# Layer-2 self-attention: queries and values kept zero-padded to 128 rows and columns

## The chip, the core and the metric

The kernel runs on one core of a Trainium2 chip. A time is the device time of one execution in microseconds. Before the change it is 7122.54 us, the median of three runs (7117.57 to 7132.04).

## The reference

The program is a perceiver of four layers; each layer adds a cross-attention, a second block and a feed-forward block to a state x of 4 x 256 tokens with 256 features. The change touches the second block of layer 2, a causal self-attention with 16 heads of 64 features and a rotation of queries and keys by position. It computes

```
proj = x @ W_in.T + b_in                      # x here is the layer norm of the state
q, k, v = proj split in three, each (4, 16 heads, 256 tokens, 64)
q, k = _rope(q, sin, cos), _rope(k, sin, cos)
att = einsum('bhqd,bhkd->bhqk', q, k) / sqrt(64)
att = softmax(where(tril, att, -inf))
y = einsum('bhqk,bhkd->bhqd', att, v)
return y @ W_out.T + b_out
```

## The kernel before

`l2_attn` (from L1651) loads its weights beside a layer norm, then runs a short phase named `w` in which VectorE makes bfloat16 copies of the identity and of the causal mask, scales a bias and adds the output bias to the state. Every phase ends with a barrier of all engines. Then it goes through the four batches, and each has three phases.

The first phase makes queries, keys and values. In 16 steps (L1687 and L1695) TensorE projects 128 features, that is two heads, of queries (steps 0 to 7) or keys (8 to 15) for 256 tokens, ScalarE adds the bias into one of three `raw` buffers, TensorE multiplies by the rotation `turn`, and VectorE does three operations: times cos (L1719), times sin (L1721), and the sum (L1725). The sum goes into `qk`, which holds two heads on the 128 partitions, 64 each. Then four value products follow (L1699), to which VectorE adds a bias (L1728).

The second phase is `attend`, a helper that the expert block of the same layer (`l2_ffn`, 32 heads a batch, rows of L1833 and L1840) also uses. Its order is written out by hand in a loop over heads: in pass i TensorE issues the scores of head i, the transposes of head i - 3 (L1583) and the products of probabilities and values of head i - 5. Three banks hold scores and three hold transposed probabilities. VectorE takes the negative row maxima (L1601), a reciprocal (L1606), the scaling (L1609) and the copy out of each pair of heads (L1614); ScalarE takes the exponentials (L1635) and the copy of the transposes (L1643).

`score` (L1735) multiplies the 64 rows of one head's queries, as the stationary operand, with the 64 rows of its keys. They are at partition 0 for even heads and at 64 for odd ones. The first block of queries needs 128 columns of keys and the second needs 256. After each, a bfloat16 product of the identity with the causal mask (L1737) adds the mask. Only that product and the transposes use all 128 rows and all 128 columns of the array. `weigh` (L1743, L1745) has 128 rows of tokens and 64 stationary columns, and writes to partitions 0 to 63 for even heads and 64 to 127 for odd ones.

The third phase multiplies by `W_out` (L1755) and adds to the state.

The trace writes a float32 product as two records of TensorE, each with its own weight load, and writes rows*columns of the stationary operand ahead of the shape: 64*128 is 64 rows and 128 columns.

Of the kernel before, what the change touches and what calls it, by code (L numbers as in the profile page):

```python
# [11 lines left out]
ALU = mybir.AluOpType  # L12
# [3 lines left out]
P = 128  # L16
B, T, C = 4, 256, 256
# [6 lines left out]
BANK = 512  # L24
H, D = 16, 16
# [67 lines left out]
def ktiles(ap):  # L93

    return ap.rearrange("(k p) n -> p k n", p=P)
# [1550 lines left out]
def l2_attn(core):  # L1646

    nc, d, ps = core.nc, core.dram, core.ps
    HD = 64
    M = H * HD // P  # L1650
    with ExitStack() as c:  # L1651
        sb = core.allocator(c)
        w_in, w_out = sb([P, CT, 3 * H * HD]), sb([P, M, C])
        b_qk, b_v, b_out = sb([P, 2 * M]), sb([P, H * HD]), sb([P, C])
        cos, sin, turn = sb([P, T]), sb([P, T]), sb([P, P])
        causal_wide, causal, identb = sb([P, P]), sb([P, P], BF16), sb([P, P], BF16)
        xb = sb([P, CT, T])
        raw, t2 = sb([P, 3, T]), sb([P, 2, T])
        qk, v, o = sb([P, 2 * M, T]), sb([P, 2, H * HD]), sb([P, M, T])
        layer_norm(core, core.x, core.xn, core.xnT, loads=[  # L1660
            (w_in[:, :, :], ktiles(d["L2_attn_W_in"])), (w_out[:, :, :], ktiles(d["L2_attn_W_out"])),
            (b_qk[:, :], d["L2_attn_b_qk"]), (b_v[:, :], d["L2_attn_b_v"]), (b_out[:, :], d["L2_attn_b_out"]),
            (cos[:, :], d["c_cos64"]), (sin[:, :], d["c_sin64"]), (turn[:, :], d["c_turn64"]),
            (causal_wide[:, :], d["c_causal"])])
        with phase(core, "w") as (block, w):
            @block.vector
            def _(dve):
                nc.vector.tensor_copy(identb[:, :], core.ident[:, :])
                nc.vector.tensor_copy(causal[:, :], causal_wide[:, :])

                nc.vector.tensor_scalar(b_qk[:, 0:M], b_qk[:, 0:M], HD ** -0.5, None, ALU.mult)
                for t in range(TT):
                    nc.vector.tensor_tensor(core.x[:, t, :], core.x[:, t, :], b_out[:, :], ALU.add)
        for b in range(B):
            with phase(core, "sliced", "product", "raw_done", "turned", "rot_done", "sum_done", "v_product",
                       "cos_done") as (block, sliced, product, raw_done, turned, rot_done, sum_done, v_product, cos_done):
                vt = [(t, n) for t in range(2) for n in range(2)]

                @block.tensor
                def _(pe):  # L1680
                    pe.wait_ge(sliced, 1)
                    for i in range(2 * M + 1):
                        if i < 2 * M:
                            if i >= 2:
                                pe.wait_ge(raw_done, i - 1)
                            for k in range(CT):
                                mm = nc.tensor.matmul(ps[:, i % 2, 0:T], w_in[:, k, i * P:(i + 1) * P], xb[:, k, :],  # L1687
                                                      start=k == 0, stop=k == CT - 1)
                            mm.then_inc(product, 1)
                        if i >= 1:  # L1690
                            j = i - 1
                            pe.wait_ge(raw_done, j + 1)
                            if j >= 2:
                                pe.wait_ge(rot_done, j - 1)
                            nc.tensor.matmul(ps[:, 2 + j % 2, 0:T], turn[:, :], raw[:, j % 3, :], start=True,  # L1695
                                             stop=True).then_inc(turned, 1)
                    for j, (t, n) in enumerate(vt):
                        for k in range(CT):
                            mm = nc.tensor.matmul(ps[:, 4 + j, :], xb[:, k, t * P:(t + 1) * P],  # L1699
                                                  w_in[:, k, 2 * M * P + n * BANK:2 * M * P + (n + 1) * BANK],  # L1700
                                                  start=k == 0, stop=k == CT - 1)
                        mm.then_inc(v_product, 1)

                @block.scalar
                def _(act):
                    for i in range(2 * M):
                        act.wait_ge(product, i + 1)
                        if i >= 3:
                            act.wait_ge(turned, i - 2)
                            act.wait_ge(sum_done, i - 2)  # L1710
                        nc.scalar.activation(raw[:, i % 3, :], ps[:, i % 2, 0:T], ACT.Identity, bias=b_qk[:, i:i + 1],
                                             scale=HD ** -0.5 if i < M else 1.0).then_inc(raw_done, 1)

                @block.vector
                def _(dve):
                    nc.vector.tensor_copy(xb[:, :, :], core.xnT[:, :, bass.ds(b * T, T)]).then_inc(sliced, 1)
                    for i in range(2 * M):
                        dve.wait_ge(raw_done, i + 1)
                        nc.vector.tensor_tensor(qk[:, i, :], raw[:, i % 3, :], cos[:, :], ALU.mult).then_inc(cos_done, 1)  # L1719
                        dve.wait_ge(turned, i + 1)  # L1720
                        nc.vector.tensor_tensor(t2[:, i % 2, :], ps[:, 2 + i % 2, 0:T], sin[:, :],  # L1721
                                                ALU.mult).then_inc(rot_done, 1)
                        dve.wait_ge(rot_done, i + 1)
                        dve.wait_ge(cos_done, i + 1)
                        nc.vector.tensor_tensor(qk[:, i, :], qk[:, i, :], t2[:, i % 2, :], ALU.add).then_inc(sum_done, 1)  # L1725
                    for j, (t, n) in enumerate(vt):
                        dve.wait_ge(v_product, j + 1)
                        nc.vector.tensor_tensor(v[:, t, n * BANK:(n + 1) * BANK], ps[:, 4 + j, :],  # L1728
                                                b_v[:, n * BANK:(n + 1) * BANK], ALU.add)

            def score(h, bank):

                base, m = HD * (h % 2), h // 2
                for tile, a, w in ((0, 0, P), (1, P, 2 * P)):
                    nc.tensor.matmul(bank[:, a:a + w], qk[base:base + HD, m, tile * P:(tile + 1) * P],  # L1735
                                     qk[base:base + HD, M + m, 0:w], start=True, stop=False, skip_group_check=True)
                    mm = nc.tensor.matmul(bank[:, a + w - P:a + w], identb[:, :], causal[:, :], start=False,  # L1737
                                          stop=True, skip_group_check=True)
                return mm

            def weigh(h, probs, out):
                base = HD * (h % 2)
                nc.tensor.matmul(out[base:base + HD, 0:T], v[:, 0, h * HD:(h + 1) * HD], probs[:, 0:T], start=True,  # L1743
                                 stop=False, skip_group_check=True)
                return nc.tensor.matmul(out[base:base + HD, P:T], v[:, 1, h * HD:(h + 1) * HD], probs[:, T:T + P],  # L1745
                                        start=False, stop=True, skip_group_check=True)

            attend(core, H, [(0, P), (P, 2 * P)], score, [(0, 0), (P, P), (2 * P, 2 * P)], weigh, 2,
                   lambda g: o[:, g, :])
            with phase(core, "ready") as (block, ready):  # L1750
                @block.tensor
                def _(pe):
                    for t in range(2):
                        for m in range(M):
                            mm = nc.tensor.matmul(ps[:, t, 0:C], o[:, m, t * P:(t + 1) * P], w_out[:, m, :],  # L1755
                                                  start=m == 0, stop=m == M - 1)
                        mm.then_inc(ready, 1)

                @block.vector
                def _(dve):  # L1760
                    for t in range(2):
                        dve.wait_ge(ready, t + 1)
                        x = core.x[:, bass.ds(2 * b + t, 1), :]
                        nc.vector.tensor_tensor(x, ps[:, t:t + 1, 0:C], x, ALU.add)
# [1545 lines left out]
```

## Time and profile before

| | |
|---|---|
| median of three runs | 7122.54 us |
| span of the profiled execution | 7117.9 us |
| its own time | only the span is known; it lies within the runs |
| TensorE busy | 5946.2 us, 84% |
| VectorE busy | 4053.9 us, 57% |
| ScalarE busy | 3123.6 us, 44% |
| GpSimd busy | 1074.3 us, 15% |

The profile follows one execution. The stage of the change lies between 5440 and 5884 us of the span. Busy shares over the span are averages over stages with different limits, so the rows below are taken from that stage and from a few others that have the same kind of work. The granted clock (PEclk) is a share of full speed: 1.00 stands for 2.4 GHz and 0.50 for 1.2 GHz. In a timeline the start of a record is measured; the end of a matrix product is modelled, so lengths are read from start to start.

### The profile page before, as it was taken

What the parts mean: (1) busy time and instruction counts of PE and PEld (TensorE: products, weight loads), DVE (VectorE), ACT (ScalarE), POOL (GpSimd) and SP (SyncE); (2) the same over time, 40 slices, a digit from 0 to 9 for tenths busy, and PEclk for the clock granted to TensorE, in tenths of its full rate; (3) what the DMA queues carried; (4) which work ended last, traced back from release to release, by engine and by line L of the source; (5) the groups of instructions that cost most, each with busy time, mean ns of one, the idle gap of its engine ahead of it and who ended that gap; (6) DMA issues with size and microseconds to landing.
All of it is one profiled execution on the core that took longest, in us unless ns stands there. A gap on an engine that the chain in (4) does not pass through costs nothing. (4 is left out here: it accounts for less than half of the span.)

```text
span 7117.9 us, 99535 instructions
## 1 busy us (share of the span) xinstructions
PE 5946.2 (84%) x34724; PEld 3275.5 (46%) x34724; DVE 4053.9 (57%) x8559; ACT 3123.6 (44%) x7764; POOL 1074.3 (15%) x1138
## 2 busy tenths in 40 slices
PE   5799898969588579999888987888877998887877
PEld 3344443423355334444345553333334655556754
DVE  5566576739511356767662334988976445525631
ACT  3455565510133135545442115988986224532211
POOL 4333231004432410101000002111100000001100
PEclk8899999979799889999998998999987769998998
DMA  3323232130488532323111114232311000031100
GB/s 115 96 77 101 79 98 60 50 110 1 157 258 258 161 95 78 90 78 87 50 35 36 36 38 136 82 96 87 87 56 48 1 1 7 1 110 50 49 16 25
DMA packets 284005, 550.46 MB, mean 77 GB/s; under 512 B 31998, under 2 KB 189572, under 8 KB 264692
## 3 DMA queue, kind: packets, MB, share of 16 engines
q1 hardware_dynamic: 265172, 494.00, 23.5%
q0 software_dynamic: 18336, 50.09, 1.9%
q8 instruction: 280, 4.59, 0.3%
q14 instruction: 217, 1.78, 0.1%
HBM read 415.25 MB, written 128.75 MB: 76 GB/s over the span
## 5 line engine op out<-in xcount | busy, mean ns | idle before, releaser
L2740 DVE TENSOR_REDUCE t<-banks 128x1 f32<-128x512 f32 x2048 | 1348.5, 688 | 364.5 <-PE banks L2619 297.6
L2848 ACT ACTIVATE t<-banks 128x1024 f32<-128x1024 f32 x1024 | 1049.0, 1025 | 712.2 <-PE banks L2647 555.9
L3079 ACT ACTIVATE t<-banks,t 128x256 f32<-128x256 f32 x2048 | 938.2, 513 | 77.6 <-DVE t L3016 55.2
L2619 PE MATMUL banks<-t 96*128 96x512 bf16 x2048 | 793.2, 396 | 139.7 <-PEq L67 81.6
L3016 DVE TENSOR_REDUCE t<-banks 128x4 f32<-128x1024 f32 x512 | 623.5, 1219 | 98.4 <-PE banks L2962 58.3
L2660 PE MATMUL banks<-t 128*17 128x256 f32 x8192 | 644.0, 386 | 15.6 <-ACT t L2816 13.5
L2647 PE MATMUL banks<-t 97*128 97x256 bf16 x4096 | 622.1, 274 | 0.0
L3079 ACT ACTIVATION_READ_ACCUMULATOR t<-banks,t 128x1 f32 x2048 | 494.3, 246 | 0.0
L2647 PEld LDWEIGHTS banks<-t 97*128 97x128 bf16 x4096 | 389.0, 99 | 224.7 <-issue 81.7
L2619 PEld LDWEIGHTS banks<-t 96*128 96x128 bf16 x2048 | 197.5, 97 | 628.5 <-DVE t L2740 419.8
L2975 PE MATMUL banks<-t 128*17 128x256 f32 x4096 | 331.2, 410 | 158.8 <-DVE t L3027 106.9
L2314 PE MATMUL banks<-xn_feat,t 128*128 128x512 f32 x640 | 355.8, 645 | 19.3 <-DMA xn_feat<-in_ctxT 14.3
L2962 PE MATMUL banks<-t 96*128 96x256 bf16 x2048 | 331.0, 288 | 44.7 <-PEq L67 24.7
L2360 POOL CAST t<-t 128x512 bf16<-128x512 f32 x144 | 87.7, 609 | 1708.7 <-DVE t L2353 1708.7
L2327 PE MATMUL banks<-t,xn_feat 128*128 128x256 f32 x1280 | 344.0, 394 | 0.0
L1635 ACT ACTIVATE t<-banks,t 128x256 f32<-128x256 f32 (+1 forms) x384 | 171.6, 452 | 332.7 <-DVE t L1601 332.6
L2962 PEld LDWEIGHTS banks<-t 96*128 96x128 bf16 x2048 | 186.2, 103 | 260.0 <-ACT t L3079 150.9
L1601 DVE TENSOR_REDUCE t<-banks 128x1 f32<-128x256 f32 (+1 forms) x384 | 136.6, 397 | 281.7 <-PE banks L1737 159.0
L2327 PEld LDWEIGHTS banks<-t,xn_feat 128*128 128x128 f32 x1280 | 229.8, 191 | 106.6 <-issue 63.8
L2660 PEld LDWEIGHTS banks<-t 128*17 128x17 f32 x8192 | 137.2, 96 | 298.1 <-issue 248.9
L576 PE MATMUL banks<-t 128*128 128x256 f32 x1024 | 239.2, 391 | 31.3 <-DMA t<-in_ctxT 31.3
L1275 DVE TENSOR_TENSOR t<-banks,t 128x192 f32<-128x192 f32 x127 | 45.4, 358 | 374.1 <-ACT t L1245 374.1
(433 smaller groups left out, 9466.4 us busy)
## 6 DMA issues: line engine op xcount, KB each, us to landing
t<-in_L_ffn_w SPq DMA_DIRECT2D x127, 640.0 KB, 5.7
t<-scratch_k SPq DMA_DIRECT2D x192, 384.0 KB
t<-scratch_k SPq DMA_DIRECT2D x192, 256.0 KB
scratch_k<-t SPq DMA_DIRECT2D x128, 384.0 KB, 15.5
xn_feat<-in_ctxT SPq DMA_DIRECT2D x80, 512.0 KB, 15.8
t<-in_ctxT SPq DMA_DIRECT2D x48, 512.0 KB
scratch_k<-t SPq DMA_DIRECT2D x192, 128.0 KB, 2.4
t<-scratch_k SPq DMA_DIRECT2D x192, 128.0 KB
```

The lines of the kernel that those rows point to most:

```text
L576: mm = nc.tensor.matmul(out, ctx[:, ch % 2, k, (2 * i + t) * P:(2 * i + t + 1) * P], wkv[:, k, kind * C:(kind + 1) * C], start=k == 0, sto ...
L2314: mm = self.core.nc.tensor.matmul(self.out, self.w[:, k, f * P:(f + 1) * P], self.ctx[:, c % 2, k, :], start=k == 0, stop=k == CT - 1)
L2327: mm = nc.tensor.matmul(self.v_out[:, t * C:(t + 1) * C], self.ctx[:, c % 2, k, (2 * f + t) * P:(2 * f + t + 1) * P], self.w_v[:, k, :], s ...
L2619: mm = nc.tensor.matmul(ps[:, 4 + g % 2, :], qstack[0:SHIFT, h, t * P:(t + 1) * P], kstack[0:SHIFT, slot(h), kc * KC:(kc + 1) * KC], start ...
L2647: mm = nc.tensor.matmul(out, kstack[:, slot(h), kt * P:(kt + 1) * P], qstack[:, h, :], start=True, stop=True)
L2660: mm = nc.tensor.matmul(ps[PART * j:PART * j + VW, OUT, 0:T], v[:, 4 * e + j, h, :], p[:, i % 3, j * T:(j + 1) * T], start=e == 0, stop=e ...
L2740: nc.vector.tensor_reduce(gm[:, h % 2, g // NK, g % NK:g % NK + 1], ps[:, 4 + g % 2, :], AX.X, ALU.max).then_inc(max_done, 1)
L2848: nc.scalar.activation(p[:, i % 3, :].rearrange("p (b t) -> p b t", b=2), ps[:, 2 * (i % 2):2 * (i % 2) + 2, :], ACT.Exp).then_inc(exp_don ...
L2962: mm = nc.tensor.matmul(ps[:, 2 * (i % 3) + j // 2, (j % 2) * T:(j % 2 + 1) * T], kstack[0:SHIFT, slot(h), kt * P:(kt + 1) * P], qstack[0: ...
L2975: mm = nc.tensor.matmul(ps[PART * j:PART * j + VW, OUT, 0:T], scaled[:, i % SL, j, :], p[:, i % SL, j * T:(j + 1) * T], start=e == 0, stop ...
L3016: nc.vector.tensor_reduce(nm[:, i % 4, :], ps[:, 2 * (i % 3):2 * (i % 3) + 2, :].rearrange("p b (j t) -> p (b j) t", j=2), AX.X, ALU.max, ...
L3079: nc.scalar.activation(p[:, i % SL, j * T:(j + 1) * T], ps[:, 2 * (i % 3) + j // 2, (j % 2) * T:(j % 2 + 1) * T], ACT.Exp, bias=nm[:, i % ...
```

## The change

Queries get a tile of their own with one head to a slot: `q` is 128 partitions by 16 heads by 256 tokens. An even head fills partitions 0 to 63 and an odd one 64 to 127, and the other half stays zero. Keys stay packed two heads to a tile. A score product then takes all 128 rows: the zeros of the queries remove the other head's keys. Values get 128 columns a head, filled in the left or right half, the other half zero; the two heads of a pair add up in the same bank, so the first of them starts it and the second ends it. Two fills on GpSimd in the phase `w` set both tiles to zero once; every batch writes the same places after that.

```diff
+        q, k, o = sb([P, H, T]), sb([P, M, T]), sb([P, M, T])
+        v = sb([P, 2, H, P])
+        halves = [(r, slice(r * HD, (r + 1) * HD)) for r in range(2)]
...
+            @block.gpsimd
+            def _(pool):
+                nc.gpsimd.memset(q[:, :, :], 0.0)
+                nc.gpsimd.memset(v[:, :, :, :], 0.0)
...
-                        nc.vector.tensor_tensor(qk[:, i, :], qk[:, i, :], t2[:, i % 2, :], ALU.add).then_inc(sum_done, 1)
+                        if i < M:
+                            for r, rows in halves:
+                                last = nc.vector.tensor_tensor(q[rows, 2 * i + r, :], t1[rows, i % 2, :],
+                                                               t2[rows, i % 2, :], ALU.add)
+                        else:
+                            last = nc.vector.tensor_tensor(k[:, i - M, :], t1[:, i % 2, :], t2[:, i % 2, :], ALU.add)
+                        last.then_inc(sum_done, 1)
...
-                        nc.vector.tensor_tensor(v[:, t, n * BANK:(n + 1) * BANK], ps[:, 4 + j, :],
-                                                b_v[:, n * BANK:(n + 1) * BANK], ALU.add)
+                        pairs = lambda ap: ap.rearrange("p (m r c) -> p m r c", r=2, c=HD)
+                        for r, columns in halves:
+                            dst = v[:, t, n * H // 2:(n + 1) * H // 2, :].rearrange("p (m r) c -> p m r c", r=2)
+                            nc.vector.tensor_tensor(dst[:, :, r, columns], pairs(ps[:, 4 + j, :])[:, :, r, :],
+                                                    pairs(b_v[:, n * BANK:(n + 1) * BANK])[:, :, r, :], ALU.add)
...
-                    nc.tensor.matmul(bank[:, a:a + w], qk[base:base + HD, m, tile * P:(tile + 1) * P],
-                                     qk[base:base + HD, M + m, 0:w], start=True, stop=False, skip_group_check=True)
+                    nc.tensor.matmul(bank[:, a:a + w], q[:, h, tile * P:(tile + 1) * P], k[:, h // 2, 0:w],
+                                     start=True, stop=False, skip_group_check=True)
...
-                nc.tensor.matmul(out[base:base + HD, 0:T], v[:, 0, h * HD:(h + 1) * HD], probs[:, 0:T], start=True,
-                                 stop=False, skip_group_check=True)
-                return nc.tensor.matmul(out[base:base + HD, P:T], v[:, 1, h * HD:(h + 1) * HD], probs[:, T:T + P],
-                                        start=False, stop=True, skip_group_check=True)
+                nc.tensor.matmul(out[:, 0:T], v[:, 0, h, :], probs[:, 0:T], start=h % 2 == 0, stop=False,
+                                 skip_group_check=True)
+                return nc.tensor.matmul(out[:, P:T], v[:, 1, h, :], probs[:, T:T + P], start=False, stop=h % 2 == 1,
+                                        skip_group_check=True)
```

The product of the raw queries or keys with cos goes to a buffer of its own (`t1`, two of them) instead of into `qk`. TensorE issues the same products in the same order. What is new in the order of the work is on VectorE and on GpSimd.

VectorE, start of the first batch: the branch into the phase, the slice of the state (the copy) and the first query step, before:

```order
L64 UNCONDITIONAL_BRANCH
L1714 UNCONDITIONAL_BRANCH
L1716 COPY t<-xn_feat 128x512
L1719 TENSOR_TENSOR t<-t 128x256
L1721 TENSOR_TENSOR t<-banks,t 128x256
L1725 TENSOR_TENSOR t<-t 128x256
```

The same place in the changed kernel, where the lines have moved by 7 to 10:

```order
L64 UNCONDITIONAL_BRANCH
L1721 UNCONDITIONAL_BRANCH
L1723 COPY t<-xn_feat 128x512
L1726 TENSOR_TENSOR t<-t 128x256
L1729 TENSOR_TENSOR t<-banks,t 128x256
L1735 TENSOR_TENSOR t<-t 64x256 x2
```

The third operation of a query step has become two, each on 64 partitions.

VectorE, end of the same phase: the last key step, the values and the first row maxima of the head loop, before:

```order
L1719 TENSOR_TENSOR t<-t 128x256
L1721 TENSOR_TENSOR t<-banks,t 128x256
L1725 TENSOR_TENSOR t<-t 128x256
L1728 TENSOR_TENSOR t<-banks,t 128x512 x4
L64 UNCONDITIONAL_BRANCH
L1594 UNCONDITIONAL_BRANCH
L1601 TENSOR_REDUCE t<-banks 128x1 x6
```

And in the changed kernel:

```order
L1726 TENSOR_TENSOR t<-t 128x256
L1729 TENSOR_TENSOR t<-banks,t 128x256
L1738 TENSOR_TENSOR t<-t 128x256
L1745 TENSOR_TENSOR t<-banks,t 128x4x64 x8
L64 UNCONDITIONAL_BRANCH
L1594 UNCONDITIONAL_BRANCH
L1601 TENSOR_REDUCE t<-banks 128x1 x6
```

A key step keeps its three operations; the four value operations have become eight of half the columns.

GpSimd, at the phase `w`, in the changed kernel (before, it had nothing in this phase, and its next work was the fill of the expert block, now L1805):

```order
L1668 UNCONDITIONAL_BRANCH
L1670 MEMSET t 128x4096
L1671 MEMSET t 128x4096
L64 UNCONDITIONAL_BRANCH
L66 ISA x15
L1803 UNCONDITIONAL_BRANCH
L1805 MEMSET t 128x2048
```

Two fills are new, ahead of the barrier (L64, L66) that ends the phase.

## Rows read from the trace of the kernel before

**Rows 1.** Busy time by stretch: length, each engine's busy time (instructions), granted clock, DMA share, GB/s

```profile
5494.00:5497.00 3.00, 3.00 (x15) 1.71 (x14) 1.02 (x4) 1.95 (x5) 0.00 (x0) 1.00 0.03 8
5500.00:5551.00 51.00, 51.00 (x153) 27.69 (x152) 16.44 (x65) 15.37 (x60) 0.00 (x0) 0.50 0.00 0
5556.00:5558.50 2.50, 2.47 (x19) 1.53 (x17) 0.42 (x1) 0.75 (x2) 0.00 (x0) 1.00 0.00 0
...
5933.00:5997.00 64.00, 64.00 (x312) 39.74 (x311) 37.05 (x129) 38.45 (x130) 0.00 (x0) 1.00 0.00 1
```

**Rows 2.** Timeline of TensorE, one steady head: start us, length us, engine, line, operation

```profile
5512.97 0.80 PE L1735 MATMUL banks<-t 64*128 64x128 f32 x2
5513.70 0.29 PE L1737 MATMUL banks<-t 128*128 128x128 bf16 x1
5513.92 1.22 PE L1735 MATMUL banks<-t 64*128 64x256 f32 x2
5515.07 0.29 PE L1737 MATMUL banks<-t 128*128 128x128 bf16 x1
...
5517.40 0.58 PE L1735 MATMUL banks<-t 64*128 64x128 f32 x1
```

**Rows 3.** Timeline of TensorE, the first two heads of the first batch

```profile
5493.79 0.46 PE L1735 MATMUL banks<-t 64*128 64x128 f32 x2 [1.47 <-PEq L67]
...
5495.13 0.48 PE L1735 MATMUL banks<-t 64*128 64x128 f32 x2
```

**Rows 4.** Timeline of TensorE, ends of loops 1 and 4, start of 4

```profile
5558.09 0.38 PE L1745 MATMUL banks<-t 128*64 128x128 f32 x2
...
5810.17 0.46 PE L1735 MATMUL banks<-t 64*128 64x128 f32 x2 [1.47 <-PEq L67]
...
5875.86 0.38 PE L1745 MATMUL banks<-t 128*64 128x128 f32 x2
```

**Rows 5.** Timeline of TensorE, head loop of the expert block, its fill and one head

```profile
5928.82 0.66 PE L1583 MATMUL banks<-ident,t 128*128 128x128 f32 x4 [0.57 <-DVE t L1609]
...
5935.97 1.13 PE L1833 MATMUL banks<-t 128*128 128x256 f32 x4
5936.94 0.60 PE L1583 MATMUL banks<-ident,t 128*128 128x128 f32 x4
5937.47 1.05 PE L1840 MATMUL banks<-t 128*32 128x256 f32 x4
5938.45 1.13 PE L1833 MATMUL banks<-t 128*128 128x256 f32 x4
```

**Rows 6.** Timeline of TensorE, one query step of the second batch

```profile
5574.57 0.60 PE L1695 MATMUL banks<-t 128*128 128x256 f32 x2
...
5575.86 0.59 PE L1695 MATMUL banks<-t 128*128 128x256 f32 x2
```

**Rows 7.** Groups by line, products of the layer-2 experts: busy us, mean ns of one

```profile
L1881 PE MATMUL banks<-t 128*128 128x128 f32 x256 | 34.4, 299 | 16.8 <-PEq L67 16.8
```

**Rows 8.** Timeline of VectorE in the same query step

```profile
5575.20 0.42 DVE L1721 TENSOR_TENSOR t<-banks,t 128x256 f32<-128x256 f32 x1
5575.66 0.43 DVE L1725 TENSOR_TENSOR t<-t 128x256 f32<-128x256 f32 x1
5576.00 0.42 DVE L1719 TENSOR_TENSOR t<-t 128x256 f32<-128x256 f32 x1
```

**Rows 9.** Groups by line on GpSimd, the zero fills

```profile
L138 POOL MEMSET t<- 128x512 f32 x6 | 6.1, 1017 | 0.3
L1790 POOL MEMSET t<- 128x2048 f32 x1 | 1.8, 1804 | 731.7 <-POOLq L67 731.7
```

**Rows 10.** Timeline of VectorE in the phase named w

```profile
5457.33 0.23 DVE L1668 CAST t<-ident 128x128 bf16<-128x128 f32 x1 [9.86 <-PEq L67]
...
5457.68 2.77 DVE L1673 TENSOR_TENSOR x_tok<-x_tok,t 128x256 f32<-128x256 f32 x8
```

**Rows 11.** Busy time by stretch, in the layer-2 cross-attention

```profile
5272.00:5278.00 6.00, 5.39 (x45) 1.98 (x46) 4.42 (x12) 6.00 (x28) 0.00 (x0) 0.72 0.14 48
```

More of the change, by code:

```diff
@@ L1657, in l2_attn @@
         xb = sb([P, CT, T])
-        raw, t2 = sb([P, 3, T]), sb([P, 2, T])
-        qk, v, o = sb([P, 2 * M, T]), sb([P, 2, H * HD]), sb([P, M, T])
+        raw, t1, t2 = sb([P, 3, T]), sb([P, 2, T]), sb([P, 2, T])
+        q, k, o = sb([P, H, T]), sb([P, M, T]), sb([P, M, T])
+        v = sb([P, 2, H, P])
+        halves = [(r, slice(r * HD, (r + 1) * HD)) for r in range(2)]
         layer_norm(core, core.x, core.xn, core.xnT, loads=[
@@ L1718, in _ @@
                         dve.wait_ge(raw_done, i + 1)
-                        nc.vector.tensor_tensor(qk[:, i, :], raw[:, i % 3, :], cos[:, :], ALU.mult).then_inc(cos_done, 1)
+                        nc.vector.tensor_tensor(t1[:, i % 2, :], raw[:, i % 3, :], cos[:, :],
+                                                ALU.mult).then_inc(cos_done, 1)
                         dve.wait_ge(turned, i + 1)
@@ L1724, in _ @@
                         dve.wait_ge(cos_done, i + 1)
-                        nc.vector.tensor_tensor(qk[:, i, :], qk[:, i, :], t2[:, i % 2, :], ALU.add).then_inc(sum_done, 1)
+                        if i < M:
[5 more added lines that the diff above has]
+                        last.then_inc(sum_done, 1)
                     for j, (t, n) in enumerate(vt):
                         dve.wait_ge(v_product, j + 1)
-                        nc.vector.tensor_tensor(v[:, t, n * BANK:(n + 1) * BANK], ps[:, 4 + j, :],
-                                                b_v[:, n * BANK:(n + 1) * BANK], ALU.add)
+                        pairs = lambda ap: ap.rearrange("p (m r c) -> p m r c", r=2, c=HD)
[3 more added lines that the diff above has]
+                                                    pairs(b_v[:, n * BANK:(n + 1) * BANK])[:, :, r, :], ALU.add)
             def score(h, bank):
-                base, m = HD * (h % 2), h // 2
                 for tile, a, w in ((0, 0, P), (1, P, 2 * P)):
-                    nc.tensor.matmul(bank[:, a:a + w], qk[base:base + HD, m, tile * P:(tile + 1) * P],
-                                     qk[base:base + HD, M + m, 0:w], start=True, stop=False, skip_group_check=True)
+                    nc.tensor.matmul(bank[:, a:a + w], q[:, h, tile * P:(tile + 1) * P], k[:, h // 2, 0:w],
+                                     start=True, stop=False, skip_group_check=True)
                     mm = nc.tensor.matmul(bank[:, a + w - P:a + w], identb[:, :], causal[:, :], start=False,
@@ L1741, in weigh @@
             def weigh(h, probs, out):
-                base = HD * (h % 2)
-                nc.tensor.matmul(out[base:base + HD, 0:T], v[:, 0, h * HD:(h + 1) * HD], probs[:, 0:T], start=True,
-                                 stop=False, skip_group_check=True)
-                return nc.tensor.matmul(out[base:base + HD, P:T], v[:, 1, h * HD:(h + 1) * HD], probs[:, T:T + P],
-                                        start=False, stop=True, skip_group_check=True)
+                nc.tensor.matmul(out[:, 0:T], v[:, 0, h, :], probs[:, 0:T], start=h % 2 == 0, stop=False,
+                                 skip_group_check=True)
+                return nc.tensor.matmul(out[:, P:T], v[:, 1, h, :], probs[:, T:T + P], start=False, stop=h % 2 == 1,
+                                        skip_group_check=True)
             attend(core, H, [(0, P), (P, 2 * P)], score, [(0, 0), (P, P), (2 * P, 2 * P)], weigh, 2,
```

## The prediction

> **What bounds the kernel now.** I read the program's span, then the busy time by stretch around the layer-2 self-attention, then TensorE's timeline inside one head, then the same views of a stage that runs the same helper on another layer.
>
> The stretch table shows the head loop of the first batch [rows 1]: from 5500 to 5551 us TensorE is busy for 51.00 of 51.00 us, VectorE for 16.44 and ScalarE for 15.37. So TensorE sets the time there, and the other two have two thirds of theirs free. The granted clock of that stretch is 0.50, the 1.2 GHz level, although TensorE never pauses in the records. Just before it, while only scores had been issued for some microseconds (5494 to 5497), it was 1.00, and just after it, in the drain where no scores are left (5556 to 5558.5), it is 1.00 again, the 2.4 GHz level. The layer-2 expert block's own head loop (5933 to 5997) goes through the same helper, with TensorE busy 64.00 of 64.00 us, and keeps 1.00 throughout.
>
> The timeline of one steady head [rows 2] gives its period: score starts at 5512.97, the next one at 5517.40, 4.43 us. Inside: the first 64-row pair takes 0.73 us to the causal product (5512.97 to 5513.70), the causal product 0.22, the second pair 1.15 (5513.92 to 5515.07), and the second causal product, the three transposes and the value products take the other 2.33.
>
> The cost of all four head loops follows from their edges. The first begins at 5493.79 [rows 3] and its last product ends at 5558.09 + 0.38 = 5558.47 [rows 4]: 64.68 us. The fourth begins at 5810.17 and ends at 5875.86 + 0.38 = 5876.24: 66.07. The second and third lie within 0.01 us of the fourth. Sum: 262.9 us.
>
> **The change part by part.**
>
> *Score and value products on the whole array.* The number of products and their streamed columns stay; only rows (64 to 128) and stationary columns of the values (64 to 128) grow. So I price a head as whole-array work at 2.4 GHz, from starts to starts in stages that have it:
> - a float32 record of 256 columns: six of them from 5574.57 to 5575.86, 0.215 us each [rows 6];
> - a float32 record of 128 columns, new weights each time: 34.4 us for 256, 0.134 each [rows 7]. It streams for half of 0.215, so its weight load sets it; a 128-column value load would cost as much;
> - a transpose: four from 5936.94 to 5937.47, 0.133 each [rows 5];
> - the bfloat16 causal product of 128 columns: half of 0.215, 0.11 (estimate from that row).
>
> A float32 product is two records. Score: 2 x 0.134 + 0.11 + 2 x 0.215 + 0.11 = 0.92. Transposes: 3 x 0.133 = 0.40. Values: 2 x 0.215 + 2 x 0.134 = 0.70. Sum 2.02 us. On top come handovers, where TensorE meets a wait between one kind of product and the next. In the expert block four score records take 5935.97 to 5936.94, 0.97 instead of 0.86, and four value records 0.98 instead of 0.86 [rows 5]: 0.11 and 0.12. I put 0.11 at each of three handovers, which gives 2.35 us a head.
>
> The bounds: 2.02 without handovers; and if each switch between float32 and bfloat16 costs what it does in the first score at full clock, that score stays at 5493.79 to 5495.13 = 1.34 us instead of 0.92 [rows 3], so 2.77. I take 2.35, because the handover row is for work of exactly this kind on the whole array.
>
> Can VectorE and ScalarE follow? They work for 16.44 and 15.37 us in 51.00, which at 4.43 us a head is 1.43 and 1.33 us [rows 1]. Both stay under 2.35, and in the expert block they carry 37.05 and 38.45 us in 64.00 without making TensorE wait. TensorE thus remains the bound. Filling and draining cost the expert block 0.57 us at its first transposes [rows 5] and a few smaller waits. I put 1.2 us a loop (0.5 to 2).
>
> One loop is then 16 x 2.35 + 1.2 = 38.8 us, four are 155.2; saving 262.9 - 155.2 = **107.7 us**. With the bounds: 16 x 2.02 + 0.5 gives a saving of 131.6, 16 x 2.77 + 2 one of 77.6.
>
> The Trainium skill (TensorE: Matmul & The Clock Gate, Part 3 on packing small matmuls) says that products on different row groups run side by side in the array, which speaks against padding; if two heads' scores shared their time like that, padding would cost up to half of 0.73 + 1.15 = 1.88 us a head, 60 us in all. The trace disagrees here: the two 64-row records of a pair follow each other, and a whole-array causal product stands between any two pairs [rows 2].
>
> *Queries written in halves.* In each of the 8 query steps of a batch VectorE's single add becomes two of half the partitions. I take each as long as the whole one. In a step now, VectorE goes from the second multiply to the add in 0.46 us (5575.20 to 5575.66) and on to the next multiply in 0.34 [rows 8]; the eight adds of the phase before average 2.77 / 8 = 0.346 [rows 10]. So a step needs 0.35 + 0.46 + 0.34 = 1.15 us of VectorE, against 5575.86 - 5574.57, 1.29 us, of TensorE [rows 6]: TensorE hides it now. With one add more it is 1.50, 0.21 beyond TensorE, 1.65 us over 8 steps. The three buffers of raw queries let TensorE run ahead about a step at first, and the key steps that follow are again TensorE's. I take 1.3 us a batch, 5.2 in all. Bounds: 0.35 a batch (a step of slack used up fully), and 8 x 0.42 = 3.4 a batch, 13.6, if the added operations stand on the path whole.
>
> *Values written in halves.* Four operations of 512 columns become eight of 256. Three of the four lie beside TensorE's next value products; the last ends the phase. Two of 256 take 0.35 + 0.42 = 0.77 us, against 2 x 0.35 = 0.69 for 512 by the same spacing: 0.08 a batch, 0.3 in all, 0 to 0.6.
>
> *Two zero fills on GpSimd.* They stand in a phase that holds VectorE from 5457.33 to 5457.68 + 2.77 = 5460.45, 3.1 us [rows 10], and all engines meet at its end. A fill of 2048 elements a partition took 1.80 us [rows 9], so 2 x 4096 take 7.2: the phase grows by 4.1 us, once. From the other side, the fills of 512 elements took 1.02 each [rows 9]; at that rate 8192 elements take 16.3, a growth of 13.2. I take 4.1, the nearer row in size. Nothing else is behind them on GpSimd, and there is no new semaphore wait; but whoever waits at the barrier waits for them.
>
> *Sum.* 7117.9 - 107.7 + 5.2 + 0.3 + 4.1 = 7019.8 on the profiled span. The median of the runs is 4.6 above that span, so **7024.4 us**. The likeliest case's own range: 7122.5 - 131.6 + 5.5 = 6996 to 7122.5 - 77.6 + 27.4 = 7072.
>
> **The rivals.**
>
> *A: the clock stays at 1.2 GHz.* Against it: the expert block's loop keeps 1.00 with whole-array scores, and the drain rises to 1.00 while its value products still use 64 columns, so what goes when the clock rises is the 64-row scores [rows 1]. For it: transposes and causal products are on the whole array already, and the clock is down all the same. Then only the gaps at the shape switches go: the first pair streams 4 x 0.107 = 0.43 us instead of 0.73 and the second 0.86 instead of 1.15 [rows 2], about 0.6 us a head. 16 x 4 x 0.6 = 38, less 9.6 of additions: 7094 us. The Trainium skill (TensorE: Matmul & The Clock Gate, Part 1 on the clock gate) ties the clock to how busy the array has lately been; if the records' busy time were that, the padding would change nothing about the clock and this rival would win. The trace disagrees: 51.00 of 51.00 us busy at 0.50 [rows 1].
>
> *B: the clock swings.* In the layer-2 cross-attention it does, 0.72 on average in a stretch with TensorE busy for 5.39 of 6.00 us [rows 11]. Halfway between 2.35 and 4.43 - 0.6 = 3.83 lies 3.1 us a head: 4 x (16 x 3.1 + 1.2) = 203, a saving of 60; 7072 us. Against it: there TensorE has pauses, here none.
>
> *C: slower.* The extra time at each score pair comes from the change between float32 and bfloat16, not from the array shape, and the clock stays low. Then nothing of the score is saved, and the value loads, now 128 columns wide, outlast the 128-column products they stand beside: at half the clock 2 x 0.134 = 0.27 us a record against 2 x 0.107 = 0.21 of streaming, for two records 0.11 a head, 7 us in all. With 9.6 of additions: 7139 us. It decides from the point where the score saves less than 16.6 / 64 = 0.26 us a head. Against it: both conditions must hold, and the clock is the larger part of the sum.
>
> **How the numbers follow.** Likeliest case 0.83, A 0.08, B 0.06, C 0.03. The range should hold 8 in 10: 7000 to 7070 takes nearly all of the likeliest case and not A or C. 0.2% is 14 us, about what can be told from no change. Faster by more: the likeliest, B, and most of A, 0.95. C is slower, 0.03. A with its additions at their upper bound (7094 + 18) ends within 14 us: 0.02.
>
> **What would show it.** In the changed profile the head loops should show a granted clock near 1.00, a head period of 2.2 to 2.5 us and TensorE still busy throughout; score to causal product in 0.27 to 0.4 us; VectorE in the query steps at 1.5 us a step; the phase of the zero fills about 7 us long. A clock of 0.50 there would make it A; a period near 2.8 at 1.00 would say that the type switch, not the array shape, made the gaps; VectorE or ScalarE busy throughout would show a new bound.

## The result: 131 us saved, 8 us below the foreseen range

The changed kernel takes 6991.96 us (median of four runs, 6985.54 to 6995.77), the kernel before, run beside it, 7123.34 (7117.57 to 7132.04): a ratio of 0.9815, 95% interval 0.9801 to 0.9829. Forecast were 7024.4 us and a range of 7000 to 7070. The sign and most of the size came as forecast; the saving was 33 us larger than the sum allowed for.

The profiled execution of the changed kernel has a span of 6993.6 us and a mean granted clock of 0.923 (before 7117.9 and 0.908). First the stretch table: the whole head loop of the first batch, then its steady middle. The columns are those of [rows 1].

```profile
5504.57:5535.65 31.08, 30.14 (x208) 25.88 (x208) 22.11 (x87) 21.92 (x81) 0.00 (x0) 1.00 0.01 2
5512.60:5530.60 18.00, 18.00 (x131) 15.93 (x130) 13.25 (x54) 12.34 (x49) 0.00 (x0) 1.00 0.00 1
```

Where 51.00 us had run at 0.50 [rows 1], the clock is 1.00 from the loop's start to its end. TensorE is still busy for 18.00 of 18.00 us, VectorE for 13.25 and ScalarE for 12.34: TensorE remains the bound. The next rows are TensorE's timeline, one steady head (scores L1751, causal L1753, transposes L1583, values L1758 and L1760):

```profile
5517.96 0.39 PE L1751 MATMUL banks<-t 128*128 128x128 f32 x2
5518.19 0.22 PE L1753 MATMUL banks<-t 128*128 128x128 bf16 x1
5518.24 0.65 PE L1751 MATMUL banks<-t 128*128 128x256 f32 x2
5518.73 0.22 PE L1753 MATMUL banks<-t 128*128 128x128 bf16 x1
5518.78 0.50 PE L1583 MATMUL banks<-ident,t 128*128 128x128 f32 x3
5519.12 0.60 PE L1758 MATMUL banks<-t 128*128 128x256 f32 x2
5519.55 0.38 PE L1760 MATMUL banks<-t 128*128 128x128 f32 x2
5519.77 0.39 PE L1751 MATMUL banks<-t 128*128 128x128 f32 x2
```

Read starts against starts: first pair 0.23 us (0.73 in [rows 2]), causal product 0.05 (0.22), second pair 0.49 (1.15), causal 0.05, transposes 0.34, value products 0.43 + 0.22. The head takes 19.77 - 17.96 = 1.81 us instead of 4.43. The edges of the loop, from the same view:

```profile
5504.57 0.46 PE L1751 MATMUL banks<-t 128*128 128x128 f32 x2 [1.53 <-PEq L67]
...
5535.27 0.38 PE L1760 MATMUL banks<-t 128*128 128x128 f32 x2
...
5577.20 0.46 PE L1751 MATMUL banks<-t 128*128 128x128 f32 x2 [1.53 <-PEq L67]
```

From 5504.57 to 5535.27 + 0.38 that is 31.08 us, where it was 64.68 in the first batch [rows 4]; the other three are equally long. Four loops come to 124.3 us, 138.6 less than the 262.9 before.

The additions, first VectorE in two query steps (cosine product L1726, sine product L1729, the two half adds L1735):

```profile
5556.19 0.42 DVE L1726 TENSOR_TENSOR t<-t 128x256 f32<-128x256 f32 x1
5556.53 0.41 DVE L1729 TENSOR_TENSOR t<-banks,t 128x256 f32<-128x256 f32 x1
5556.98 0.85 DVE L1735 TENSOR_TENSOR t<-t 64x256 f32<-64x256 f32 x2
5557.86 0.43 DVE L1726 TENSOR_TENSOR t<-t 128x256 f32<-128x256 f32 x1
```

A step takes 1.67 us of VectorE. From the end of one loop to the start of the next there are 41.55 us, three times (5535.65 to 5577.20 in the rows above); in the trace of before there were 40.10, 39.73 and 39.74. So a batch's remainder grew by 1.45, 1.82 and 1.81 us, and by 1.6 in the first batch. The phase of the fills, GpSimd's rows and then VectorE's:

```profile
5462.08 3.51 POOL L1670 MEMSET t<- 128x4096 f32 x1 [279.81 <-POOLq L67]
5465.53 3.66 POOL L1671 MEMSET t<- 128x4096 f32 x1
...
5462.12 3.55 DVE L1675 CAST t<-ident 128x128 bf16<-128x128 f32 x1 [9.82 <-PEq L67]
5462.26 3.47 DVE L1676 CAST t<-t 128x128 bf16<-128x128 f32 x1
5465.66 3.55 DVE L1678 TENSOR_SCALAR t<-t 128x8 f32<-128x8 f32 x1
5465.72 3.92 DVE L1680 TENSOR_TENSOR x_tok<-x_tok,t 128x256 f32<-128x256 f32 x8
5470.35 0.43 DVE L1723 COPY t<-xn_feat 128x512 f32<-128x512 f32 x1 [0.71 <-PEq L67]
```

From its first cast to the copy of the next phase are 8.23 us; before there were 3.82. So the account of the span reads: loops -138.6, remainders +6.7, fills +4.4, and +4.8 from stages that lie before this one, since its first cast comes at 5462.12 where it came at 5457.33 [rows 10]. The sum is -122.7; the spans differ by 124.3. The 4.8 us lie ahead of anything that the change touches, and they vary from kernel to kernel: in the experiments below that first cast lies anywhere from 5455.72 to 5466.69.

### The profile page after: what moved, and what is told of

It is laid out like the page before. It is cut to its first block and busy times, and to the rows that moved or that the text cites. A ratio compares the mean times of both kernels' runs of the same rounds, so it can differ in the third digit from the quotient of the medians.

```text
span 6993.6 us, 99585 instructions
## 1 busy us (share of the span) xinstructions
PE 5808.4 (83%) x34724; PEld 3229.1 (46%) x34724; DVE 4067.7 (58%) x8607; ACT 3125.3 (45%) x7764; POOL 1084.1 (16%) x1140
## 5 line engine op out<-in xcount | busy, mean ns | idle before, releaser
L3094 ACT ACTIVATION_READ_ACCUMULATOR t<-banks,t 128x1 f32 x2048 | 523.4, 274 | 0.0
L2329 PE MATMUL banks<-xn_feat,t 128*128 128x512 f32 x640 | 357.7, 649 | 18.3 <-DMA xn_feat<-in_ctxT 14.4
L1514 PE MATMUL banks<-xn_feat,t 128*128 128x512 f32 x512 | 224.7, 600 | 10.6 <-PEq L67 10.6
```

What stands on the lines that cost most here:

```text
L2329: mm = self.core.nc.tensor.matmul(self.out, self.w[:, k, f * P:(f + 1) * P], self.ctx[:, c % 2, k, :], start=k == 0, stop=k == CT - 1)
L3094: nc.scalar.activation(p[:, i % SL, j * T:(j + 1) * T], ps[:, 2 * (i % 3) + j // 2, (j % 2) * T:(j % 2 + 1) * T], ACT.Exp, bias=nm[:, i % ...
```

## Experiments

Each is one kernel; all but the last were run once. Single times of the kernel before spread from 7117 to 7132 us, so differences smaller than that are read from the heads, loops and phases in the trace.

**1. The queries alone.** The query half of the change; the values stay packed, 64 columns a head:

```diff
-        v = sb([P, 2, H, P])
+        v = sb([P, 2, H * HD])
...
-                nc.tensor.matmul(out[:, 0:T], v[:, 0, h, :], probs[:, 0:T], start=h % 2 == 0, stop=False,
+                nc.tensor.matmul(out[base:base + HD, 0:T], v[:, 0, h * HD:(h + 1) * HD], probs[:, 0:T], start=True,
```

> Only the queries are padded (scores on 128 rows); values keep 64 columns a head. If 64-row products hold the clock down, it is 1.00 in the head loop, and a head takes the 1.81 us of the full change plus the two shape switches around the value products (0.11 and 0.12 in the expert block): about 2.0 us, some 13 us more than the full change over 64 heads, less a saved fill of 3.6. If 64-column products hold it down as well, the clock stays near 0.50 and a head is above 3.5 us.

Measured: 7005.63 us (the kernel before on the same chip 7121.27), clock 1.00 in the steady loop. TensorE's timeline, one head (scores L1747, causal L1749, values L1755 and L1757):

```profile
5526.91 0.49 PE L1583 MATMUL banks<-ident,t 128*128 128x128 f32 x3
5527.33 0.65 PE L1755 MATMUL banks<-t 128*64 128x256 f32 x2
5527.82 0.38 PE L1757 MATMUL banks<-t 128*64 128x128 f32 x2
5528.13 0.49 PE L1747 MATMUL banks<-t 128*128 128x128 f32 x2
5528.45 0.22 PE L1749 MATMUL banks<-t 128*128 128x128 bf16 x1
...
5529.05 0.50 PE L1583 MATMUL banks<-ident,t 128*128 128x128 f32 x3
```

The head takes 2.14 us, 0.33 more than with both halves. The products are as many and as long; what differs is that TensorE goes from 128 to 64 stationary columns and back once a head. Transposes to values take 0.42 instead of 0.34, the value products 0.49 + 0.31 instead of 0.43 + 0.22, and the first score pair behind them 0.32 instead of 0.23. The loop takes 34.51 us (5500.61 to 5535.12) instead of 31.08. The weight loads show both switches, first to 64 columns and then back:

```profile
5527.33 0.19 PEld L1755 LDWEIGHTS banks<-t 128*64 128x64 f32 x2 [0.17 <-issue]
...
5528.13 0.30 PEld L1747 LDWEIGHTS banks<-t 128*128 128x128 f32 x2 [0.17 <-issue]
```

Each time the load starts together with its product (5527.33 and 5528.13), 0.17 us after the load ahead of it ended; elsewhere in the head it runs beside the record ahead. The Trainium skill (TensorEngine Tiling (Array Packing), Key Properties) says that TensorE must empty itself before it changes the tiling mode. These gaps agree with it, and their size here is the 0.33 us for there and back.

**2. The values alone.** The scores go back to 64 rows on packed queries, the values stay padded:

```diff
-                    nc.tensor.matmul(bank[:, a:a + w], q[:, h, tile * P:(tile + 1) * P], k[:, h // 2, 0:w],
-                                     start=True, stop=False, skip_group_check=True)
+                    nc.tensor.matmul(bank[:, a:a + w], qk[base:base + HD, m, tile * P:(tile + 1) * P],
+                                     qk[base:base + HD, M + m, 0:w], start=True, stop=False, skip_group_check=True)
```

> Only the values are padded (128 columns); scores stay on 64 rows. If the rows decide, the clock stays 0.50 and a head loses only the switch around the values, 4.43 to about 4.1 or 4.2 us, total about 7110 us. If what counts is how much of the array is in use over a head, from rows or columns, this gives a good part of the gain: clock well over 0.50, total under 7080 us.

Measured: 7119.38 us, no difference from before that one run can tell. The stretch table, steady heads:

```profile
5526.00:5544.00 18.00, 18.00 (x57) 11.98 (x55) 5.64 (x22) 5.12 (x20) 0.00 (x0) 0.50 0.00 0
```

The clock is 0.50, the head 4.23 us (5533.90 to 5538.13) instead of 4.43. The four loops take 250.3 us (61.91, 63.22, 61.92 and 63.22) instead of 262.9, so this half by itself saves 12.6 us there: the value products run whole, but at 1.2 GHz. The run's time hides it, as one fill adds 3.3 us and the first cast of the stage comes at 5466.69, 9.4 us later than before.

**3. All rows, without the padding.** In the kernel before, the score products take all 128 rows of the packed queries and keys. Each score is then the sum of two heads' scores; nothing is filled and nothing written in halves:

```diff
-                    nc.tensor.matmul(bank[:, a:a + w], qk[base:base + HD, m, tile * P:(tile + 1) * P],
-                                     qk[base:base + HD, M + m, 0:w], start=True, stop=False, skip_group_check=True)
+                    nc.tensor.matmul(bank[:, a:a + w], qk[:, m, tile * P:(tile + 1) * P],
+                                     qk[:, M + m, 0:w], start=True, stop=False, skip_group_check=True)
```

> Leaves out the padding: scores read all 128 rows of the packed queries and keys, so each is the sum over both heads of a pair. Nothing is added on VectorE or GpSimd. By the row theory the head loop is that of the run with padded queries only (1.00, about 2.0 us a head), and the phases outside the loop are those of the kernel before, so the difference of the two runs outside the loop is the price of the halves and one fill, about 4 + 4 x 1.4 us. If zeros in the array matter, the head period or the clock differs from that run.

Measured: 6998.49 us, clock 1.00, the same loop of 34.51 us as in experiment 1. So in this kernel the rows of the score products bring the clock up, without the padding and without the values. The time lies 122.8 us below the kernel before on that chip, and the four loops take 138.0 us, 124.9 less than the 262.9 of before. The edit also takes away the score pairs' shape switches; it doesn't part these from the rows. Experiment 1 has the same loop plus what the queries' padding costs. By the traces that is 9.9 us: 3.3 for the fill and 6.6 in the four batches. The two times differ by 7.1, as the stage begins 2.7 us earlier in experiment 1.

**4. Three times the transposes.** In the changed kernel each head transposes three times, six records more, to measure what a record of 128 columns costs in this loop:

```diff
-                        for a, b in turns:
+                        for a, b in turns * repeat:
...
-                   lambda g: o[:, g, :])
+                   lambda g: o[:, g, :], repeat=3)
```

> The changed kernel with each head's three transposes issued three times (six records more a head). If the streamed columns set the time of a head and weight loads run ahead, a record costs 0.107 us and a head goes from 1.81 to 1.81 + 6 x 0.107 = 2.45 us. If each record waits for its own load (0.134, as predicted), it goes to 2.61 us, and had the first two thirds of the loads been hidden by the long products, somewhere between.

Measured: 7036.29 us. TensorE's timeline:

```profile
5533.57 1.15 PE L1583 MATMUL banks<-ident,t 128*128 128x128 f32 x9
5534.56 0.60 PE L1758 MATMUL banks<-t 128*128 128x256 f32 x2
...
5536.04 1.15 PE L1583 MATMUL banks<-ident,t 128*128 128x128 f32 x9
```

Nine records take 0.99 us, 0.110 each, and the head grows by 0.66 to 2.47 us. A whole loop grows from 31.08 to 40.55 us (5505.98 to 5546.54), so the four grow by 37.9; the time grew by 44. The price of 0.133 a record, which the prediction used, would have given 0.80 a head. A record whose weights are new every time costs its streaming here, half of the 0.215 of [rows 6], and its weight load is hidden beside the record ahead.

**5. The kernel before with three times the transposes.** It asks whether the 64-row scores are by themselves what holds the clock down. The scores stay on 64 rows, the values on 64 columns; only whole-array work is added, by the edit of experiment 4.

> The kernel before with each head's three transposes issued three times: six more whole-array records a head, all 64-row scores left in place. If the 64-row products alone hold the clock down, it stays 0.50 and a head goes from 4.43 to 4.43 + 6 x 0.213 = 5.7 us, total about 7200 us. If the share of whole-array work over a head decides, the clock rises and the head gets shorter in spite of the added work, to 3 us or less, total under 7060 us.

Measured: 7091.98 us, 31 less than the kernel before on the same chip (7123.05), with 384 records more. The stretch table, first loop, early and late:

```profile
5505.00:5515.00 10.00, 10.00 (x36) 6.71 (x37) 2.99 (x13) 3.31 (x13) 0.00 (x0) 0.50 0.00 0
5520.00:5540.00 20.00, 20.00 (x122) 13.54 (x120) 8.89 (x35) 8.81 (x35) 0.00 (x0) 1.00 0.00 1
```

The clock falls to 0.50 early in the loop, as before, but then rises to 1.00 and stays there, with the 64-row scores still running. So such scores alone do not keep it low. The timeline of one late head gives the price of the shapes at 2.4 GHz (scores L1735, causal L1737):

```profile
5518.96 1.15 PE L1583 MATMUL banks<-ident,t 128*128 128x128 f32 x9
...
5520.84 0.48 PE L1735 MATMUL banks<-t 64*128 64x128 f32 x2
5521.26 0.23 PE L1737 MATMUL banks<-t 128*128 128x128 bf16 x1
5521.42 0.70 PE L1735 MATMUL banks<-t 64*128 64x256 f32 x2
...
5522.11 0.61 PE L1583 MATMUL banks<-ident,t 128*128 128x128 f32 x4
```

A head with nine transposes takes 3.15 us here. The first pair takes 0.42 against 0.23 on the whole array, its causal product 0.16 against 0.05, the second pair 0.62 against 0.49. Part of the first difference is the switch back from the 64-column values, which experiment 1 has too (its first pair takes 0.32). A head like that of experiment 1 with nine transposes would take 2.14 + 0.66 = 2.80 us, so the 64 rows cost 0.35 us a head even at 2.4 GHz.

**6. Every other head on 64 rows.** In the changed kernel the even heads' scores leave the zero rows out:

```diff
+                    rows = slice(HD * (h % 2), HD * (h % 2) + HD) if h % 2 == 0 else slice(0, P)
-                    nc.tensor.matmul(bank[:, a:a + w], q[:, h, tile * P:(tile + 1) * P], k[:, h // 2, 0:w],
+                    nc.tensor.matmul(bank[:, a:a + w], q[rows, h, tile * P:(tile + 1) * P], k[rows, h // 2, 0:w],
```

> The changed kernel with the scores of even heads on 64 rows again (values as changed). If any steady dose of 64-row products holds the clock down: 0.50 and a mean head of about 4.0 us, total about 7110 us. If the mean over a few heads counts: 1.00, with the shape switches of every other head, about 2.1 us a head, total about 7010 us; or a clock that swings, in between.

Measured: 7033.33 us. The stretch table, first loop, early and late, and then the whole third loop:

```profile
5512.00:5520.00 8.00, 8.00 (x30) 5.61 (x30) 4.29 (x18) 3.48 (x14) 0.00 (x0) 0.50 0.00 0
5524.00:5537.00 13.00, 13.00 (x84) 10.27 (x83) 8.63 (x35) 8.20 (x34) 0.00 (x0) 1.00 0.01 1
...
5672.32:5707.51 35.19, 34.09 (x208) 26.14 (x208) 22.14 (x87) 20.68 (x80) 0.00 (x0) 1.00 0.01 1
```

In the first loop the clock again falls early and comes back. So it does in the second and the fourth, but the third, with the same instructions, stays at 1.00 throughout: it takes 35.19 us, the others 40.19, 41.81 and 38.66. What the loop's products are does not settle it alone. At 1.00 two heads take 4.16 us (5525.80 to 5529.96), 0.54 more than two whole ones: the price of one 64-row head among whole ones.

**7. Whole-array scores, but starved.** In the changed kernel each score product waits for the exponentials of the head ahead of it, and ScalarE computes these twice. Every shape stays whole; only time without TensorE work is added:

```diff
-                        if i >= 3:
-                            pe.wait_ge(exp_done, 2 * (i - 2))
+                        if i > lag:
+                            pe.wait_ge(exp_done, 2 * (i - lag))
...
-                   lambda g: o[:, g, :])
+                   lambda g: o[:, g, :], lag=0, again=2)
```

> The changed kernel, all products on the whole array, but each score waits for the exponentials of the head before, and the exponentials are computed twice: TensorE streams for 1.72 of some 4 us a head, 0.43, as little as in the kernel before (1.72 of 4.43). If rows alone decide, the clock stays 1.00. If the share of streamed columns decides, it falls to 0.50 or swings, and the rows were only one way to that.

Measured: 7151.08 us, slower than the kernel before. The stretch table, first loop, early and late:

```profile
5512.00:5528.00 16.00, 10.96 (x40) 7.97 (x40) 3.94 (x17) 6.91 (x27) 0.00 (x0) 0.50 0.00 0
5536.00:5556.00 20.00, 11.21 (x73) 9.12 (x71) 7.71 (x30) 11.51 (x45) 0.00 (x0) 1.00 0.00 1
```

Whole rows do not keep the clock at 1.00 either: it is 0.50 early in the loop, before and while the first value products come in. Later it is 1.00, with TensorE busy for 11.21 of 20.00 us, a smaller share than the 10.96 of 16.00 of the slow stretch. So neither the rows alone nor the busy time of the records alone tells the clock. Two steady heads at 0.50, just ahead of the rise:

```profile
5525.78 0.79 PE L1757 MATMUL banks<-t 128*128 128x128 f32 x2 [0.83 <-ACT t L1637]
...
5530.50 0.79 PE L1757 MATMUL banks<-t 128*128 128x128 f32 x2 [0.83 <-ACT t L1637]
```

They lie 4.72 us apart, with a pause of 0.83 us in each.

**8. The expert block on the whole array too.** If a shape switch costs TensorE what experiment 1 shows, the layer-2 expert block, which weighs with 32 columns [rows 5], should gain from the same step. Its values are padded to 128 columns; this change's own values are stored in 192 columns a pair of heads, so that one operation writes both heads and a quarter as much is filled:

```diff
-            qz, vz = sb2([P, NH, T]), sb2([P, 2, NH, 32])
+            qz, vz = sb2([P, NH, T]), sb2([P, 2, 2, 17 * P])
...
-                        mm = nc.tensor.matmul(out[32 * g:32 * g + 32, 0:T], vz[:, t, h, :], probs[:, t * T:(t + 1) * T],
+                        mm = nc.tensor.matmul(out[:, 0:T], vz[:, t, h // 16, h % 16 * P:(h % 16 + 1) * P],
...
-        v = sb([P, 2, H, P])
+        v = sb([P, 2, M, 2 * P])
...
-                nc.gpsimd.memset(v[:, :, :, :], 0.0)
+                nc.gpsimd.memset(v[:, :, :, HD:P], 0.0)
```

> The changed kernel with the values of the expert block's head loop padded to 128 columns as well (one strided copy, zeros half on GpSimd and half on ScalarE), and the values of this change in 192 columns a pair, so that one operation writes them and a quarter of the zeros is filled. If the 0.11 and 0.12 that were taken for handovers are switches of the array's shape, and the transposes stream at 0.107, an expert head goes from 2.475 to 4 x 0.215 + 4 x 0.107 + 4 x 0.215 = 2.15 us, 128 of them 42 us; with about 2 us more filling there and 3 less here, near 6950 us. If they are waits between kinds, the head stays above 2.4 us and the total near 6985 us.

Measured: 6958.86 us (four runs, 6955.35 to 6966.66), against 7123.05 for the kernel before on that chip: ratio 0.9772, interval 0.9756 to 0.9789, which lies wholly below that of the change itself. It beats both kernels. TensorE's timeline of the expert block, one head (transposes L1583, values L1857, scores L1851), and after it GpSimd and VectorE at the fills:

```profile
5906.71 0.60 PE L1583 MATMUL banks<-ident,t 128*128 128x128 f32 x4
5907.15 1.03 PE L1857 MATMUL banks<-t 128*128 128x256 f32 x4
5908.02 1.03 PE L1851 MATMUL banks<-t 128*128 128x256 f32 x4
5908.88 0.60 PE L1583 MATMUL banks<-ident,t 128*128 128x128 f32 x4
...
5459.50 1.10 POOL L1671 MEMSET t<- 128x1024 f32 x1
...
5459.63 0.99 DVE L1678 TENSOR_SCALAR t<-t 128x8 f32<-128x8 f32 x1
```

The head takes 2.17 us instead of 2.48 (5935.97 to 5938.45 in [rows 5]), 0.31 for the switch to 32 columns and back, at a clock that was 1.00 before and is 1.00 now. Four score records now take 0.86 where they took 0.97, four transposes 0.44 for 0.53, four value records 0.87 for 0.98.

## Why the prediction missed

**The bound and the clock: as foreseen.** TensorE set the time at 1.2 GHz, and sets it now at 2.4 GHz. Rivals A (clock stays low), B (clock swings) and C (type changes make the gaps) did not come: the granted clock is 1.00 in all four loops, and the causal products between float32 pairs cost 0.05 us. Experiment 3 shows that putting the scores on all rows is what raised it in this kernel.

**The price of a head: the step that failed.** The term was 2.02 us of records plus 3 x 0.11 of handovers, 2.35 us; it measured 1.81, below even the bound without handovers. In 64 heads that is 34.6 us; the loops' fill and drain, 31.08 - 16 x 1.81 = 2.1 us where 1.2 was put, gave 3.7 back. That is the 31 us by which the loops beat the sum. Three things were mispriced:

- *The handovers* (0.33). They were read off the expert block [rows 5], and taken for waits between kinds of product. They were the price of switching between 128 and 32 columns: experiment 8 removes the switch, and with it its scores lose 0.11 us, its transposes 0.09 and its values 0.11. The changed loop has no switch left, so it has no handover.
- *The 128-column records* (0.16: four of them at 0.134 took 0.11 each, and three transposes put at 0.40 took 0.34). The 0.134 was a mean over 256 records [rows 7] from stretches at both clock levels, as the rows below show. The prediction put its length down to the weight load; it was the clock. The 0.133 contained the switch behind the transposes, to the 32 columns. Experiment 4 shows 0.110.
- *The causal products* (0.12: two of them at 0.11, and they took 0.05). Half of a 256-column float32 record was taken for a 128-column bfloat16 product; the trace shows it to be half of that again.

Against these the score pairs took 0.07 us more than their streaming of 2 x 0.11 and 2 x 0.215. So 2.02 - 0.16 - 0.12 + 0.07 gives the measured 1.81.

**The lower bound was no bound.** Its rows for 128 columns held half the clock or a switch. Two stretches of the products of [rows 7], in the trace of before: length, busy time of their records and of their weight loads, granted clock, DMA share, GB/s.

```profile
6311.97:6316.50 4.53, 4.53 (x21) 4.53 (x22) 0.50 0.78 235
6325.40:6329.40 4.00, 3.84 (x32) 3.65 (x32) 1.00 0.65 191
```

At 0.50, 21 records take 4.53 us; at 1.00, 32 take 3.84, which is 0.12 each with the modelled end of the last one. The second stretch would have given a price much nearer to 0.110. The range was drawn from the bound and did not hold 6992.

**The additions: nearly as priced.** 1.45 to 1.82 us a batch against 1.38, and the fills 4.4 against 4.1. That the batches came out so near is in part luck. The query step takes 1.67 us of VectorE instead of the foreseen 1.50: from the first half add to the next multiply are 0.88 us, where 0.69 was put. But TensorE first ran further ahead than the one step assumed: in the second batch its steps follow each other at its own 1.3 us until 5553.98, five steps in, and only then at VectorE's 1.67.

**What lowers the clock: only partly as told.** The prediction put it down to the 64-row scores. For this kernel that decides (experiment 3), but experiments 5, 6 and 7 show both converses: loops with 64-row scores that run at 1.00, and a loop of whole-array products that falls to 0.50. In 5 and 7 the clock fell early in each of the four loops, in 6 in three of them, where the first scores run without transposes and value products between them. Once these ran too, the clock came back in 5, 6 and 7, but in the kernel before and in experiment 2 it stayed at 0.50 until the drain. Pauses do not tell the two apart: the heads of experiment 7 ahead of the rise have 0.83 us of pause in 4.72, a head of the kernel before none in 4.43 [rows 2], and both stream the same columns at the same clock. So the gaps at the switches do not by themselves explain the low clock either. What does differ is how much of the work uses the whole array. That this decides is argued and not shown, and whether the level already reached plays a part stays open.

## What to carry to other kernels

Where TensorE is busy without a pause and yet at half the clock, look for products that use part of the array's rows (64 stationary columns left it at 1.00 in experiment 1). Padding them with zeros streams no more columns, and here it doubled the clock of the loop. Padding rows or columns also takes away the switches, which cost 0.31 to 0.54 us a head even where the clock was high already. Price a record from a stretch that has the same shapes, the same clock and no switch, and check the granted clock of every stretch that goes into a mean. A lower bound must come from the fastest row of its kind, not from the nearest.

## What the runs showed of the hardware

VectorE's casts beside a fill on GpSimd were stretched to the end of the fill: 3.55 us for a cast that took 0.23 before [rows 10], and in experiment 8 the scalar operation beside the 1.10 us fill took 0.99, where it had taken 3.55 beside the 3.66 us one. In experiment 1, with the first fill only, the phase is 7.1 us long, the fill and then VectorE's eight adds, not the longer of the two; in experiment 3, without a fill, the cast takes 0.23 again. The prediction had let the fill and VectorE run side by side. It came out nearly right for two fills by luck, because VectorE's eight adds run beside the second: seven of them start 0.34 us apart while it lasts, and the phase's last add ends 0.46 us behind it, where eight adds alone take 2.77 [rows 10]. The Trainium skill (SBUF — State Buffer, Who interferes with whom) says that a VectorE cast or scalar operation in its two-port mode and a GpSimd operation take turns at a shared pair of ports, the later one waiting for the whole of the other; a VectorE operation with two inputs in SBUF meets a GpSimd operation that reads there, not one that only writes, as a fill does. The rows agree with both.
